# The first two token groups of a pre-LN layer on eight cores: centring moved from tokens to weights, one program block, row sums over four steps, another order of the down units

### What is the reference?

```python
# x: (4, 4096, 2048)
def _layernorm(x, eps=1e-5):
    return (x - mean(x)) / sqrt(var(x) + eps)

q, k, v = x @ wq, x @ wk, x @ wv      # 16 query heads, 4 key/value heads, 128 wide
q = rms_norm(rope(q)); k = rms_norm(rope(k))
p = softmax(where(causal, q @ k.T / sqrt(128), -10000))
attn = (p @ v) @ wo

x = x + attn_block(layernorm(x))
x = x + (silu(h @ w_gate.T) * (h @ w_up.T)) @ w_down.T    # h = layernorm(x), 8192 hidden
```

### What was edited?

Keys and values of groups 0 and 1 are made from tokens that are not centred, with weights from which the mean over the input channels has been subtracted; five extra units (A) make those means with matmuls against 1/D, and DVE subtracts them (CW, CV). The tokens themselves are centred later, only in the core's own half, after the value units have read them, because the queries need it (CN). The key weights of two heads are loaded ahead of the tokens, the four key units of those two heads for group 0 run in the same loop as the statistics, piece by piece as tokens arrive, and units use all eight banks. Half of the squares of group 1 go to DVE. Row sums of full steps are taken over four steps (eight matmuls, two per quarter). Down units run in the order 5, 0, 4, 1, 7, 2, 6, 3, and the last one stores its halves separately. The token sums for the second batch are cut into eight pieces. The attention and feed-forward programs of each engine stand in one block, with semaphore waits in place of the block boundary.

```diff
+NSUM = 4
...
+DOWN = (5, 0, 4, 1, 7, 2, 6, 3)
...
+        cb[:, 384:512] = 1.0 / D
...
-        for i, b in enumerate((6, 7, 0, 1)):
-            unit("X", 0, i % 2, i // 2, None, b)
-        unit("C", 0, 0, 0)
         kp = [piece("k", h) for h in range(NKV)]
-        keys(0, kp)
-        values(0)
-        stats(1)
-        keys(1, kp)
-        values(1)
+        self.a_unit = [unit("A", 0, 0, 0, kp[0], 4), unit("A", 0, 1, 0, kp[1], 2)]
+        stats(0, (6, 7, 0, 1))
+        key(0, 0, kp[0], (4, 5))
+        key(0, 1, kp[1], (2, 3))
+        self.a_unit += [unit("A", 0, 2, 0, kp[2], 6), unit("A", 0, 3, 0, kp[3], 7)]
+        column(0, 0)
+        key(0, 2, kp[2], (6, 7))
+        self.a_unit.append(unit("A", 0, 4, 0, None, 1))
+        for m in range(4):
+            value(0, m, 4 + m % 2)
+        key(0, 3, kp[3], (6, 7))
+        for m in range(4, 8):
+            value(0, m, 4 + m % 2)
+        stats(1, (6, 7, 4, 5))
+        key(1, 0, kp[0], (6, 7))
+        column(1, 4)
+        key(1, 1, kp[1], (5, 4))
+        key(1, 2, kp[2], (6, 7))
+        key(1, 3, kp[3], (5, 4))
+        for m in range(8):
+            value(1, m, (6, 7, 5, 4)[m % 4])
+        self.last_in = dict(at_bank)
...
-                    if i < noff and i % 2 == 0 or i == noff:
+                    if i < noff and i % NSUM == 0 or i == noff:
...
+            if un.g == 1 or un.g == 0 and un.a > 3:
+                self.add("CN", un.g, un.a)
...
+        for _ in range(2):
+            self.load_piece()
+        at = []
         for dk in range(DK):
             self.add("LX", 0, dk)
-            self.at_x[0] = self.dma(0, 2.4)
-        for _ in range(4):
+            at.append(self.dma(0, 1.75))
+        self.add("CS", 0)
+        for _ in range(2):
             self.load_piece()
...
+            group(range(x0, x0 + 4), at[dk], dk, range(x0 + 4, x0 + 8))
...
+            self.add("XSQ", x1 + 1, dk)
+            self.add("XSD", dk)
+            group(range(x1, x1 + 4), self.at_x[1], dk, ())
...
+                if un.kind == "A":
+                    if un.a < NKV:
+                        return avg, ring[un.piece % RING][:, dk * 128:dk * 128 + 128]
+                    return avg, qy[1][:, dk * 512:dk * 512 + 512]
...
+                        if un.kind == "Q" or un.kind in "KV" and un.g > 1:
+                            e.wait_ge(v_cn, centred(un.g))
...
+                        if un.kind == "V" and un.g == 0 and un.a == 0 and dk % 4 == 0:
+                            e.wait_ge(v_cv, dk // 4 + 1)
...
+                                mm = quarter(qd % 4, ones32, probs[st.n % NPROB], c, q0, n,
+                                             bt[0].first and qd < 4, False)
...
+                    if un.a == 0 and un.g < 2:
+                        e.activation(A(op[un.g], un.half * 256, [[512, 128], [64, 4], [1, 64]]),
+                                     A(ps, un.bank * 512, [[4096, 128], [128, 4], [1, 64]]),
+                                     AF.Copy, scale=1.0 / D)
...
+                elif it[0] == "CN":
+                    g, dk = it[1], it[2]
+                    if g < 2:
+                        e.wait_ge(t_un, max(plan.v_unit[g, dk], plan.k_last if g == 0 else 0) + 1)
+                        x = A(xgs[g], dk * 128, [[DK * 1024, 128], [1024, DK], [1, 64]])
+                        tt(x, x, A(op[g], dk * 64, [[512, 128], [0, DK], [1, 64]]),
+                           ALU.subtract).then_inc(v_cn, 1)
+                    else:
                         if dk == 0:
                             e.wait_ge(a_xe, 4 * (g + 1))
                         x = xgs[g][:, dk * 1024:dk * 1024 + 1024]
                         tt(x, x, t1[0][:, :], ALU.subtract).then_inc(v_cn, 1)
...
+                elif it[0] == "CW":
+                    un = units[it[1]]
+                    e.wait_ge(t_un, un.u + 1)
+                    w = ring[un.piece % RING]
+                    cols = A(w, 0, [[2048, 128], [128, DK], [1, 128]])
+                    tt(cols, cols, A(ps, un.bank * 512, [[4096, 128], [0, DK], [1, 128]]),
+                       ALU.subtract).then_inc(v_cw, 1)
+                elif it[0] == "CV":
+                    q = it[1]
+                    e.wait_ge(a_av, 1)
+                    w = A(qy2, 8192 + q * 2048, [[2 * 8192, 128], [512, 4], [1, 512]])
+                    tt(w, w, A(yc, 0, [[512, 128], [0, 4], [1, 512]]), ALU.subtract).then_inc(v_cv, 1)
...
-                for i in range(DK // 2):
+                for i in DOWN:
...
-                    late = kind == "D" and i == 0
...
+                late = kind == "D" and i == DOWN[0]
...
+                    if at is not None and at < 7:
+                        e.wait_ge(d_xl[at // 2], 16)
+                        token_sums(e, at, 1)
...
+                    for at, i in enumerate(DOWN):
+                        if i < 4 and g < NG - 1:
+                            continue
+                        if g == NG - 1 and b and at == DK // 2 - 1:
+                            e.wait_ge(v_m2, kd + at + 1)
+                            e.dma_start(out=out[b, 2 * i + 1, :, :],
+                                        in_=sums(i)[:, 1024:2048]).then_inc(d_rt[i], 16)
+                            e.wait_ge(v_c, kd + at + 1)
+                            e.dma_start(out=out[b, 2 * i, :, :],
+                                        in_=sums(i)[:, 0:1024]).then_inc(d_rt[i], 16)
+                            continue
+                        e.wait_ge(v_c, kd + at + 1)
+                        if g == NG - 1:
+                            give(b, i, d_rt[i] if i < 4 else d_fs[i % 2])
+                        else:
+                            park(b, i, d_fs[i % 2])
+                        if i in (4, 5):
+                            e.wait_ge(d_fs[i % 2], 32 * (n + 1))
+                            fetch(b, i + 2, d_fl[i % 2])
...
         with nc.Block() as blk:
+            @blk.tensor
+            def _(e):
+                attention_tensor(e)
+                feed_forward_tensor(e)
```

More of the change, by code:

```diff
@@ L389, in after_unit @@
             self.free[u] = self.act(t, 0.3)
+        elif un.kind == "A":
+            if un.a < NKV:
+                self.add("CW", u)
+                self.free[u] = self.dve(t, 2.3)
+            else:
+                self.add("AE", u)
+                self.free[u] = self.act(t, 0.7)
+                self.at_v[0] = self.at_v[1] = t + 3.0
+                for q in range(4):
+                    self.add("CV", q)
+                    self.dve(self.free[u], 2.3)
         elif un.kind in "KQ":
@@ L401, in after_unit @@
             if un.kind == "K" and un.g == 0 and un.a == NKV - 1 and un.half == 1:
+                self.k_last = u
+                self.add("TQ")
+                self.dve(0, 1.4)
                 self.add("CS", 1)
+                for m in range(4):
+                    self.add("CN", 0, m)
+                    self.dve(t, 1.2)
             if un.kind == "Q" and un.a == NH - 1 and un.g in (1, 2):
@@ L570, in run, with one, group @@
         self.pairs_done = self.pairs_seen = 0
-        self.add("CS", 0)
+        def one(u):
+            self.add("MM", u, 0, DK)
+            self.t = max(self.t, self.at_piece.get(self.units[u].piece, 0.0)) + 1.0
+        def group(us, k, dk, us_first):
+            for u in us:
+                self.add("MM", u, dk, dk + 1)
+            for u in us_first:
+                self.add("MM", u, dk, dk + 1)
+            self.t = max(self.t, k) + MMT * (len(us) + len(us_first))
+        for _ in range(2):
+            self.load_piece()
@@ L583, in run @@
         for _ in range(2):
             self.load_piece()
+        for u in self.a_unit[:2]:
+            one(u)
+            self.after_unit(u)
+        x0 = self.a_unit[1] + 1
         for dk in range(DK):
[L587 to L593, removed]
-            self.after_unit(u)
-        self.pos = 4
@@ L596, in run @@
-        self.limit = self.window_end[0]
+            self.add("XSQ", x0 + 1, dk)
+            self.add("XSQ", x0 + 3, dk)
+            group(range(x0, x0 + 4), at[dk], dk, range(x0 + 4, x0 + 8))
+        self.ta = max(self.ta, self.t)
+        for u in range(x0, x0 + 4):
+            self.after_unit(u)
+        self.add("VAR", 0)
+        self.dve(self.ta, 2.3)
+        self.add("RST", 0)
+        self.act(self.tv, 2.3)
+        for u in self.a_unit[2:4]:
+            one(u)
+            self.after_unit(u)
@@ new lines, in run @@
+        self.add("TAB", 0)
+        self.dve(self.ta, 2.6)
+        self.add("MM", self.c_unit[0], 0, DK)
+        self.after_unit(self.c_unit[0])
+        h2 = self.c_unit[0] + 1
+        for u in (h2, h2 + 1):
+            self.add("MM", u, 0, DK)
+            self.t += DK * MMT
+        self.add("MM", h2 + 2, 0, DK)
+        self.t = max(self.t, at_v) + DK * MMT
+        for u in (x0 + 4, x0 + 5, h2 + 2, x0 + 6, x0 + 7, h2, h2 + 1):
+            self.after_unit(u)
+        self.limit = self.window_end[0]
@@ new lines, in run @@
+        self.pos = h2 + 3
```

(179 more changed lines are left out.)

1466 lines of the change are left out of this document (698 added, 768 removed).

### What did one profiled run look like?

One profiled execution on the slowest core, in us unless ns is written; L12 is line 12 of the kernel. 1 busy time (PEld: TensorE's weight loads), 2 busy tenths in 40 slices (PEclk: granted clock), 3 DMA queues, 4 the chain that ended last, 5 costly groups with the idle time before them and its releaser, 6 DMA issues.

```text
span 4044.6 us, 56467 instructions; the slowest of 8 cores (4030.9 to 4044.6 us)
## 1 busy us (share of the span) xinstructions
PE 3777.5 (93%) x18089; PEld 1679.9 (42%) x18448; DVE 2218.2 (55%) x3140; ACT 1425.4 (35%) x1948; POOL 1184.6 (29%) x1219
## 2 busy tenths in 40 slices
PE   6798889989999888999999999999999999999999
PEld 2343334434443333444444444444444444444444
DVE  4358444615352153475575575577665665565664
ACT  3344455665667773221221221221221221221221
POOL 3022201301130000234334334335334334334334
PEclk8899889999999999999999999999999999999999
DMA  9022733555144227655755755747745645556546
GB/s 152 16 42 38 148 85 59 100 115 110 24 79 82 43 45 145 155 103 104 152 101 105 151 100 105 156 96 188 185 89 117 138 84 126 125 93 130 121 84 177
DMA packets 164520, 431.60 MB, mean 107 GB/s; under 512 B 14736, under 2 KB 35344, under 8 KB 163856
## 3 DMA queue, kind: packets, MB, share of 16 engines
q0 software_dynamic: 95600, 297.83, 42.6%
q1 hardware_dynamic: 68640, 130.15, 9.8%
HBM read 662.80 MB, written 62.91 MB: 179 GB/s over the span
## 4 chain that ended last, share of the span: by engine, by line
PE 53%; DMA 4%; issue 1%; DVE 1%; another core or an unknown queue 0%; ACT 0%; SPq 0%; POOL 0%; DVEq 0%; ACTq 0%; POOLq 0%
PE ps L1438 53%; DMA scr_o<-fs 2%; DMA fs<-scr_o 2%; DMA raw<-wd 0%; PE ps L1499 0%; PE ps L1496 0%; DVE fs L1638 0%; DVE fs L1628 0%; ACT m L1515 0%; DVE raw L851 0%; SPq L1651 0%; SPq L1655 0%; ACT m L1511 0%; DVE xt L858 0%
## 5 line engine op out<-in xcount | busy, mean ns | idle before, releaser
L1034 ACT ACTIVATE probs<-ps 128x1024 bf16<-128x1024 f32 (+1 forms) x576 | 545.2, 950 | 385.9 <-PE ps L955 375.6
L1438 PE MATMUL ps<-gt,raw 128*128 128x512 bf16 x2008 | 474.7, 386 | 39.8 <-DVE fs L1628 28.3
L1511 ACT ACTIVATE m<-ps 128x512 f32<-128x512 f32 x192 | 114.7, 597 | 1069.3 <-PE ps L1438 1069.3
L1438 PE MATMUL ps<-xa,raw 128*128 128x512 bf16 x2005 | 482.2, 381 | 7.5 <-PEq L874 5.2
L1438 PE MATMUL ps<-xa,scomb 128*128 128x512 bf16 x2001 | 478.7, 379 | 2.5
L1438 PE MATMUL ps<-xt,raw 128*128 128x512 bf16 x2009 | 459.9, 379 | 2.1
L1399 POOL TENSOR_TENSOR m<-m,m 128x512 f32<-128x512 f32 x192 | 271.9, 1416 | 540.0 <-ACT m L1515 539.9
L1438 PE MATMUL ps<-gt,scomb 128*128 128x512 bf16 x1504 | 350.7, 379 | 1.7
L984 PE MATMUL ps<-probs,vT 128*128 128x512 bf16 (+7 forms) x1250 | 324.2, 349 | 28.7 <-DVE yc L1135 23.2
L955 PE MATMUL ps<-qy,kT 128*128 128x512 bf16 (+6 forms) x1231 | 322.3, 350 | 20.8 <-ACT probs L1034 13.2
L1438 PEld LDWEIGHTS ps<-gt,raw 128*128 128x128 bf16 x2048 | 201.7, 99 | 290.6 <-issue 59.1
(11 more groups left out here) (148 smaller groups left out, 4632.8 us busy)
## 6 DMA issues: line engine op xcount, KB each, us to landing
raw<-wg POOLq DMA_DIRECT2D x128, 512.0 KB, 7.1
raw<-wu POOLq DMA_DIRECT2D x128, 512.0 KB, 7.0
raw<-wd POOLq DMA_DIRECT2D x128, 512.0 KB, 7.0
ring<-wo POOLq DMA_DIRECT2D x64, 512.0 KB, 6.2
fs<-scr_o SPq DMA_DIRECT2D x64, 512.0 KB, 9.1
ring<-wq POOLq DMA_DIRECT2D x48, 512.0 KB, 5.2
scr_o<-fs SPq DMA_DIRECT2D x48, 512.0 KB, 11.0
op<-xo SPq DMA_DIRECT2D x64, 256.0 KB, 4.3
```

What stands on the lines that cost most here:

```text
L1034: e.activation(probs[st.n % NPROB][:, 0:st.ncol], ps[:, (k % 2) * 1024:(k % 2) * 1024 + st.ncol], AF.Exp, scale=SCALE).then_inc(a_ex, 1)
L1438: mm = e.matmul(bank(x), weights(k, m, i), moving(kind, m, i), start=m in (1, 2, 3) and i == 0, stop=i == 7, skip_group_check=m > 3)
L1511: e.activation(m3[:, :], bank(x), AF.Copy).then_inc(a_sn, 1)
```

### How long did it take before?

| what | value |
|---|---|
| median of 3 runs | 4116.27 us (4077.69 to 4667.87) |
| profiled execution | 4046.12 us |
| span of its slowest core | 4044.6 us |
| PE busy | 3777.5 us (93%) |
| DVE, ACT, POOL busy | 55%, 35%, 29% |
| mean granted clock over the cores | 0.974 to 0.978 |
| 0 to 220 us | PE busy 153.88 us, 604 matmuls, clock 0.86 |
| 70 to 80 us | PE busy 9.95 us, 47 matmuls, clock 1.00 |
| 220 to 1640 us | PE busy 1278.48 us, clock 0.97 |
| 1640 to 4044 us | PE busy 2345.12 us, clock 0.99 |

### Faster or slower?

Run time went down by 3.3%.

| | before | after |
|---|---|---|
| runs that the ratio compares | 4076.26, 4077.69 us | 3942.64, 3943.28 us |
| profiled execution | 4046.12 us | 3943.28 us |
| span of its slowest core | 4044.6 us | 3941.7 us |
| PE busy | 3777.5 us (93%) | 3769.7 us (96%) |
| granted clock over the cores | 0.974 to 0.978 | 0.983 to 0.987 |

The ratio is 0.9671, with a 95% interval of 0.963 to 0.9713: 3.3% faster. The medians over all runs (4096.98 and 4133.9 us) hold executions in which some cores ran at a low clock throughout, and the ratio leaves them out. The traced execution of the kernel before took 4046.12 us, 30 us less than the two that the ratio compares; against it the gain is 2.5%.

A forecast was written before the change was run, and what follows sets the result against it. PE was taken to bound the kernel (3777.5 us busy of 4044.6). Terms summed to 108 us of 4045, or 2.7%; that share, applied to a level between the median before and its profiled run, gave 3975 us, range 3915 to 4040.

The forecast's parts named there:

- the row sums: Attention: a four-matmul batch holds PE 0.33 us, needing 0.22; 96 of 192 batches go, up to 19 us, 10 taken.
- the down units: Feed-forward: eight PE waits for fetched sums (28.3 us) and slow matmuls after each; worth 52 us at most, 42 taken.
- the seam: Block boundary between attention and feed-forward: PE waits 5.2 us and the first matmuls after it are slow; 7 us.
- the tail and the second batch's token sums: Kernel's end and the token sums for the second batch: together 4 us off.
- that term: Start: centred weights let group 1 keys follow statistics at once, and two heads' keys fill the token wait; 45 us off.
- keys under the loading of the tokens: Start: keys of two heads fill the wait for tokens, 64 matmuls, 14 us, within the 45 us taken off.
- The strongest way to the other side: Attention: four-step sums hold probability buffers, exponentials wait, 90 us back; start gives little; ends at 4130 us; slower 0.04.

### Why the prediction held as a sum and missed in three terms

The forecast was 3975 us in a range of 3915 to 4040 and a sum of 108 us off the span. The kernel took 3943 us (ratio 0.9671, 0.963 to 0.9713), and in the traces the median span of the cores fell by 108.8 us. That the sum agrees to 1 us is luck: the term of the row sums was 20 us too small, those of the down units and the seam together some 18 us too large, and 4 us for the tail and the second batch's token sums did not show. The 32 us between forecast and measurement are not an error of the sum but of the level. The forecast took 2.7% off about 4085 us; from the traced execution of the kernel before, 4046 us, the sum gives 3938 us. The ratio compares runs of 4076 and 4078 us; why they took 30 us more than the traced one is not known, as no trace of them exists, and later runs of the same kernel beside the experiments took from 4047 us on. One reading was rough: the about 540 matmuls of the first 200 us are 519 on core 4, whose rows the forecast used, and up to 539 on another.

**Main cause: tokens of the first two groups are no longer centred between their statistics and their keys.** Forecast 45 us, measured 44.6 us (first scores at 266.4 and 221.8 us). With only group 1 centred on DVE again, first scores came 23.6 us later, and one PE wait of 23.2 us stood in the trace; with group 0 centred as well and its early keys moved behind the statistics, 26.3 us more, 271.7 us in all, which is past the kernel before. So with both groups centred nothing of the gain is left, though that kernel keeps the eight banks and the squares split between two engines; what these are worth was not tried alone. In numbers of the engines: 16 operations of 1.22 us (19.5 us) stood between two pieces of PE work, and over them and the matmuls behind them PE had a granted clock of 0.73 on average (core 2, 150 to 200 us), so for part of that time the lower of its two levels, 1.2 and 2.4 GHz. On the weights the same work is done while tokens and values' weights are still arriving.

**Of that term, keys under the loading of the tokens are not the reason.** The forecast named both, centred weights and keys that fill the wait for tokens (14 us of matmuls). With these matmuls alone moved behind the statistics, first scores came 3.4 us later, because PE had room behind them: 229 matmuls from 50 to 100 us in place of 179. Work moved into a wait gains only what the next wait does not give back.

**The down units: forecast 42 us, measured 31.3 us.** The mechanism was right: units that share a buffer stood too close, PE waited eight times for sums to be parked and fetched, and the new order leaves one such wait on the slowest core (none to two on the others). With the order 0 to 7 alone put back, the feed-forward stage took 2391.3 in place of 2360.0 us, with 23.7 us in the eight waits of one core. The size was off twice. The 28.3 us of waits were read on the slowest core, where the median of the eight is 23.8 us; with the old order put back PE was idle for 19.3 us more. And 3 us of half clock were put behind every wait, from one place where 16 matmuls took 6.5 us; PE's busy time grew by 12.0 us, which is 1.5 us for each of eight waits. Behind another wait of the same core 16 matmuls took 3.61 us, at full clock (timeline of the kernel before, core 4):

```profile
2237.22 3.61 PE L1438 MATMUL ps<-gt,raw 128*128 128x512 bf16 x16 [2.38 <-DVE fs L1628]
```

**The row sums: forecast 10 us, measured 30.1 us, and 33.7 us when sums over two steps were put back.** The forecast priced only the switch into and out of a batch, 0.2 us for each of 96, and took half of it. It never asked what the first batch of a head waits for. That batch writes the bank from which ACT still reads the row sums of the head before, for their reciprocals, and over two steps it comes while ACT is at it. Two kernels with 144 batches each show it: with two steps first and fours behind, the stretch from first to last scores took 1294.8 us, with four first and twos behind 1275.0 us. So 19.8 us hang on the place of the batches and not on their number. The waits for ACT in the sums alone grew by 12.5 us on the slowest cores (20.3 against 7.8) and by 14.0 us in the median (21.8 against 7.8), while some others shrank; in all PE was idle for 10.7 us more, and busy for 9.1 us more at a granted clock of 0.96 in place of 0.97. The two kernels also differ in how the later batches are spread over the heads, so that all of it is due to the first batch is argued from these waits. The other 48 batches cost 5.2 us, 0.11 us each, hardly more than the 3.7 us by which this stretch moves on its own. Twice that, 10.4, and 19.8 make 30.2 us, as much as was gained. The 33.7 us hold four cores at a granted clock of 0.95; on the other four it was 28 us. The trial also put back the time that the plan reckons for a batch, which was not tried alone.

The switch itself is seen in the trace: four matmuls of 512 columns in four quarters hold PE 0.33 us, eight hold it 0.55 us, so 0.11 us of a batch are not columns. The Trainium skill, TensorEngine Tiling (Array Packing), Key Properties, says that a change of tiling mode drains the engine; the trace agrees so far as 0.11 us go there, but does not show what PE does in them.

**The seam: forecast 7 us, measured about nothing.** The forecast took the wait at the block boundary for gone and never asked what the stage behind would then wait for. The stretch from the last scores to the first feed-forward matmul fell by 5.0 us, but with the old order of down units put back the stage behind was 5.4 us longer than before the change, within what this stretch moves on its own (up to 6.6 us). That kernel has the new tail and the new token sums too, so of the 11 us forecast for seam, tail and token sums none is seen. From the start of PE's last feed-forward matmul to the end it is 4.8 us in place of 5.6, so the tail gave 0.8 us. In the changed kernel a wait of 6.7 us for ACT stands in the stage (1.3 to 7.0 us on the eight cores), which waits for tokens whose loads now start 8.6 us after the stage's first matmul and not 0.1 us. That the later loads are the cause was read from the trace and not tried alone.

**The strongest way to the other side** was that sums over four steps would hold the six probability buffers and make exponentials wait. Nothing of it is seen: waits of PE for exponentials were 13.2 us before and 13.9 us after. Its 4130 us were not what its own terms give either: 4085 us less the 63 us of the other terms, plus 90, is 4112 us.

### What carries over to other kernels?

Where an elementwise pass over the data stands between its statistics and the matmuls, move it to the operand that is there earlier (here the mean over the input channels is taken off the weights once, and not off every token), and price it by the hole in PE's work, busy time and clock together. When work is batched differently, look not only at the cost of a batch but at what the first one waits for: here the place of the batches was worth 19.8 us and the overhead of all 96 about 10 us. Read waits on the median core and more than one place of low clock before multiplying by their number, and after a boundary is removed look in the next 40 us for the wait it stood in front of.

### What did the runs show of the hardware?

- PE keeps its pace under full loading: 128x512 matmuls start every 0.216 us (19 to 44 us after) while the DMA moves 189 GB/s (core 7). The Trainium skill, TensorE: Matmul & The Clock Gate, Back-to-back issue gap, gives for an isolated matmul of 512 columns at 2.4 GHz a gap of about 216 ns; in this trace a whole stream of weight loads and matmuls keeps that gap.
- Of the eight waits of core 4 for fetched sums, the two shortest were followed by full clock (2.38 us by 16 matmuls in 3.61 us, 2.56 us by 8 in 1.89 us). Behind the six others, 3.08 to 5.21 us, the first matmuls went at half clock: 8 in 3.50 us behind 3.08 us, 16 in 5.30 us behind 3.22 us, 16 in 6.50 us behind 5.21 us.
